# Second layer-norm deviations from VectorE to GpSimd, and all text gathers at the start, in a fused 16-sample vision-and-text block

## The chip, the cores and the metric

One core of one Trainium2 chip. The metric is the device time of one execution in microseconds. The engines are TensorE (PE in the profile), VectorE (DVE), ScalarE (ACT), GpSimd (POOL) and SyncE (SP), which issues DMAs.

## The reference

Sixteen samples, each of 384 rows of 256: 256 rows from an image, 128 rows from text.

```python
h = edges(gray(x))                                   # 256 x 256 a sample
h = concatenate([h, (U * s @ Vt)[x_txt]], axis=1)    # 128 text rows a sample
h = h + attention(layernorm(h))                      # 16 heads of 16, window of 128
h = h + ffn(layernorm(h))                            # 3/4 of the rows, by a router score, gelu(x @ w)
h = h + ssm(layernorm(h))                            # linear recurrence over the rows, in its eigenbasis
h = h + moe(layernorm(h))                            # shared expert + top 2 of 8 experts, d_ff 1024
```

Here `layernorm` is `(x - mean) / sqrt(var + 1e-5)`. The text rows are rows of a 25000 x 64 table `U`, picked by 128 ids a sample, times `s`, times `Vt`.

## The kernel before, in words

The work runs in a pipeline over blocks, one block for each sample b. While the attention of block b runs, the rest of the engines' time is filled with the head of block b+1 (edges, text, first layer norm, projections), the chain of block b-1 (feed-forward, recurrence, last layer norm, router, shared expert's first half) and the late part of block b-2 (shared expert's second half, the ranks of the rows in their experts' lists, and GpSimd's `dispatch`, six scatters of list entries to `slot_dram`). After block 15's late part a last stage runs the eight experts over chunks of 256 rows.

Each engine has its own program, written out by hand as `sequence(b, ...)`, and semaphores tie them. VectorE, ScalarE and TensorE go through 33 slots s a block. Slot s has one unit of attention, two heads of one row tile: TensorE makes the scores of unit s, VectorE takes their maximum (L1198), ScalarE the exponential (L842), TensorE transposes the probabilities of an earlier unit (L1696), ScalarE copies them out (L834). Scores of unit s wait for the exponential of unit s-2. To a slot belong other operations too, by constants: `TEXT = 3`, `TURN1 = 12`, `CONV = 15`, `RANK = 1`, `NT = 3`. Before block 0 stands a start in which every engine loads and prepares. Block 0 has `first=True` and interleaves the making of the eigenvalue powers (`powers(n)`, L1052 to L1063, slots 2 to 10).

A layer norm has four steps on VectorE: `statistics` (L1068, L1072), `deviations` (the reciprocal root by three Newton steps on 128 x 3 values, a row of small operations that each wait for the one before), `normalise` (L1093), and from there TensorE transposes. The chain of a block has three: the first has its `deviations` on VectorE (in `chain_start`, n = 0), the second too (slot `RANK + NT + 4` = 8, n = 1), the third on GpSimd (`chain_deviations(b, 2)`, L646 to L656). The second's `normalise` writes `xc` in slot 11, and TensorE's `turn_chain` (L1753) in slot 12 reads it. The head's layer norm has its `deviations` on GpSimd too.

GpSimd's `sequence` is a list in one order: `dispatch(b-2)` with a wait for its scatters to land, `direct_term`, `states`, the head's deviations, the chain's third deviations, `shared_residual`, the gather of the text rows of block b+2 (L609, L612), `residual`.

The text of block b+1: ScalarE copies the gathered rows `u_rows` into `ub` in slot 1 (L795), TensorE transposes them in slot 3 (L1621), VectorE's `make_text` scales them to `usT` in slot 4 (L1118), TensorE's `text` multiplies by `vt` in slot 5 (L1626), ahead of a part of the down-projection of block b-2 (L1781, slots 2 to 5, 7 and 8), and VectorE's `text_in` (L1124) copies the result in slot 6. The down-projection of slot 7 waits for that copy.

Buffers share rooms: `rot` lies over `k_hi` and `k_lo`, `cum` over `q_lo`, `st` over `xcT_lo`. The keys and queries are split into rounded parts and copied by DMA into `qs` and `ks`, stacked; each of the four pairs of heads has a semaphore `stacked[g]`. For block 0 SyncE issues the key transfers in `stack_first_keys` and ScalarE the query transfers.

Of the kernel before, what the change touches and what calls it, by code (L numbers as in the profile page):

```python
# [64 lines left out]
CHAIN_STEPS = 18 + 2 * ROOT_STEPS  # L65
# [15 lines left out]
def build(nc, t):  # L81
    with ExitStack() as ctx:
# [38 lines left out]
        id_col = sb("id_col", [P, 1], I32)  # L121
        u_rows = sb("u_rows", [P, R])
# [171 lines left out]
        u_gathered = dma_signal("u_gathered", 16)  # L294
        id_ready = signal("text_id_ready", 1)
# [69 lines left out]
        chain_pool_step = signal("chain_pool_step", LN_STEPS)  # L365
# [240 lines left out]
        def _(pool):  # L606
            def gather_text(b):
                pool.wait_ge(ub_ready.sem, ub_ready.at(b - 1, 1))
                pool.tensor_copy(id_col[:], ids[:, bass.ds(b, 1)]).then_inc(id_ready.sem, 1)  # L609
                pool.wait_ge(id_ready.sem, id_ready.at(b - 1, 1))  # L610
                pool.sem_inc(pool_go.sem, 1)
                pool.indirect_dma_start(u_rows[:], None, t["U"], bass.IndirectOffsetOnAxis(id_col[:, 0:1], axis=0)  # L612
                                        ).then_inc(u_gathered.sem, 16)

            pool.wait_ge(ids_loaded.sem, ids_loaded.at(0, 16))
            pool.indirect_dma_start(u_rows[:], None, t["U"], bass.IndirectOffsetOnAxis(ids[:, 0:1], axis=0)
                                    ).then_inc(u_gathered.sem, 16)
# [40 lines left out]
            def chain_deviations(b, n):  # L658
                chain_pool_step.steps = 0
                deviations(lnc, stats_ready, rstd_ready, chain_pool_step, b, n)  # L660
# [43 lines left out]
            def sequence(b, att, late, chain, head, ahead):  # L704
                if chain:
                    if late and att:
                        dispatch(b - 2)
# [10 lines left out]
                if ahead:  # L718
                    gather_text(b + 2)
# [4 lines left out]
            gather_text(1)  # L724
            residual(0)
            pool.wait_ge(slots_cleared.sem, slots_cleared.at(0, 48))
            sequence(0, True, False, False, True, True)
            pool.wait_ge(late_loaded.sem, late_loaded.at(0, NLATE))
            sequence(1, True, False, True, True, True)
            with pool.Fori(2, NB - 2) as b:  # L730
                sequence(b, True, True, True, True, True)
            sequence(NB - 2, True, True, True, True, False)
            sequence(NB - 1, True, True, True, False, False)
            sequence(NB, False, True, True, False, False)
# [253 lines left out]
        def _(dve):  # L988
# [270 lines left out]
            def chain(b, s, last):  # L1259
# [33 lines left out]
                if s == RANK + NT + 3:  # L1293
                    chain_rows(b, 1)
# [763 lines left out]
```

## Time and profile before

| | |
|---|---|
| median of 3 runs | 2039.92 us (2032.95 to 2041.56) |
| the profiled execution | 2041.56 us, its span 2039.8 us |
| busy of the span | PE 94%, DVE 68%, ACT 52%, POOL 36% |
| mean granted TensorE clock | 0.979 |
| start, until block 0 | to about 54 us |
| blocks 0 to 15, attention | to about 1345 us |
| late parts, then the experts | to the end |

Of the 2041.56 us the span holds 2039.8; 1.8 us lie around it. The chain that ended last is 70% TensorE, 13% VectorE, 9% issue, 3% GpSimd and 3% ScalarE. Times in rows are from the start of the span.

### The profile page before, as it was taken

Reading aid. Unit: us, or ns where it says so; the run is one execution under the profiler, and the core shown is the slowest. Engines: PE = TensorE matmul, PEld = TensorE weight load, DVE = VectorE, ACT = ScalarE, POOL = GpSimd, SP = SyncE. Lnnn points to the kernel's source line nnn. Section 1 sums busy time; section 2 is a strip of 40 time slices with the busy share of each in tenths; the row PEclk is TensorE's granted clock in tenths of the full one; section 3 lists DMA queues with packets and bytes.
Section 4 is the critical chain, followed back from the end, with each engine's and each line's share of the span. In section 5 each row is a group of like instructions: output and inputs, shape, how many; then the busy total and the mean of one; then the engine's idle time right before and its main releaser. Section 6 shows DMA issues by size and latency. Waiting matters only on the chain.

```text
span 2039.8 us, 45632 instructions
## 1 busy us (share of the span) xinstructions
PE 1915.3 (94%) x14119; PEld 1621.7 (80%) x14120; DVE 1380.8 (68%) x3947; ACT 1068.4 (52%) x2510; POOL 736.3 (36%) x1074
## 2 busy tenths in 40 slices
PE   5779999999999999999999999888999999999997
PEld 4557777777777777777777777667999999999997
DVE  5767777778777677777777777754665565555653
ACT  1545556555455565564555555531664564655653
POOL 2003333233333242333332432224455454545544
PEclk9879999999999999999999999988999999999999
DMA  4321121220211202212112021011542242323222
GB/s 133 92 49 50 31 71 32 54 66 28 55 54 32 70 28 58 62 31 55 53 33 70 23 63 45 18 58 36 167 89 45 43 90 46 86 45 90 47 44 41
DMA packets 81093, 116.59 MB, mean 57 GB/s; under 512 B 20964, under 2 KB 61508, under 8 KB 78724
## 3 DMA queue, kind: packets, MB, share of 16 engines
q1 hardware_dynamic: 54372, 84.16, 15.3%
q0 software_dynamic: 23360, 27.91, 8.4%
q10 hardware_dynamic: 3312, 3.94, 0.7%
q8 instruction: 22, 0.36, 0.1%
q14 instruction: 27, 0.22, 0.0%
HBM read 51.58 MB, written 26.71 MB: 38 GB/s over the span
## 4 chain that ended last, share of the span: by engine, by line
PE 70%; DVE 13%; issue 9%; POOL 3%; ACT 3%; ACTq 1%; SPq 0%; DVEq 0%; POOLq 0%; DMA 0%
PE ps L1960 14%; PE ps L1768 7%; PE ps L1781 5%; PE ps L1971 5%; PE ps L1972 5%; PE ps L1973 5%; PE ps L1639 4%; PE ps L1611 3%; PE ps L1696 3%; PE ps L1716 3%; PE ps L1687 2%; PE ps L1688 2%; PE ps L1758 2%; DVE mx L1198 2%; PE ps L1819 2%
## 5 line engine op out<-in xcount | busy, mean ns | idle before, releaser
L842 ACT ACTIVATE prob<-ps,mx 128x256 f32<-128x256 f32 (+1 forms) x768 | 296.3, 446 | 203.4 <-DVE mx L1198 186.4
L960 ACT ACTIVATE hid_hi<-ps,b 128x256 fp32r<-128x256 f32 x408 | 205.8, 505 | 276.2 <-PE ps L1960 276.2
L1198 DVE TENSOR_REDUCE mx<-ps 128x2 f32<-128x512 f32 (+1 forms) x384 | 228.0, 597 | 127.1 <-PE ps L1688 105.9
L1541 DVE TENSOR_TENSOR hid_lo<-hid_full,hid_hi 128x256 fp32r<-128x256 f32 x408 | 171.4, 426 | 144.6 <-ACT hid_full L963 140.7
L834 ACT ACTIVATE pT<-ps 128x512 f32<-128x512 f32 (+1 forms) x384 | 203.3, 535 | 107.8 <-PE ps L1696 84.0
L755 POOL DMA_INDIRECT result<-yb,idx_o x102 | 179.1, 1756 | 163.2 <-DVE yb L1558 146.7
L1971 PE MATMUL ps<-w_hi,hid_hi 128*128 128x256 f32 x816 | 230.0, 282 | 0.0
L1972 PE MATMUL ps<-w_lo,hid_hi 128*128 128x256 f32 x816 | 225.5, 276 | 0.0
L1973 PE MATMUL ps<-w_hi,hid_lo 128*128 128x256 f32 x816 | 225.3, 276 | 0.0
L1696 PE MATMUL ps<-ident,prob 128*128 128x128 f32 x1280 | 207.9, 277 | 6.2 <-ACT prob L842 6.1
L963 ACT ACTIVATE hid_full<-ps,b 128x256 f32<-128x256 f32 x408 | 206.2, 505 | 0.0
L1688 PE MATMUL ps<-ks,qs 96*128 96x512 f32 (+1 forms) x384 | 201.5, 525 | 0.0
L1696 PEld LDWEIGHTS ps<-ident,prob 128*128 128x128 f32 x1280 | 160.8, 143 | 45.4 <-ACT prob L842 12.9
L1781 PE MATMUL ps<-sw,hid 128*128 128x256 f32 x768 | 184.2, 385 | 2.6 <-ACT g L869 1.0
L1687 PE MATMUL ps<-mask_bf,ident_bf 128*128 128x512 bf16 (+1 forms) x384 | 136.7, 356 | 41.0 <-ACT prob L842 30.3
L699 POOL DMA_INDIRECT slot_rows<-pay,row_i x96 | 103.3, 1076 | 198.8 <-DVE tok L1391 174.3
L1960 PE MATMUL ps<-xg_hi,w_hi 128*128 128x256 f32 x816 | 165.1, 284 | 2.4 <-DVE xg_lo L1534 1.2
L1960 PE MATMUL ps<-xg_hi,w_lo 128*128 128x256 f32 x816 | 164.4, 283 | 0.0
L1960 PE MATMUL ps<-xg_lo,w_hi 128*128 128x256 f32 x816 | 164.4, 283 | 0.0
L1781 PEld LDWEIGHTS ps<-sw,hid 128*128 128x128 f32 x768 | 138.9, 190 | 31.6 <-issue 7.2
L1972 PEld LDWEIGHTS ps<-w_lo,hid_hi 128*128 128x128 f32 x816 | 153.4, 188 | 0.0
L1971 PEld LDWEIGHTS ps<-w_hi,hid_hi 128*128 128x128 f32 x816 | 153.3, 188 | 0.0
(312 smaller groups left out, 4292.3 us busy)
## 6 DMA issues: line engine op xcount, KB each, us to landing
w_raw<-in_w SPq DMA_DIRECT2D x16, 1024.0 KB
xin<-in_x SPq DMA_DIRECT2D x32, 384.0 KB, 3.7
ks<-k_hi SPq DMA_DIRECT2D x256, 48.0 KB, 2.1
qs<-q_hi SPq DMA_DIRECT2D x120, 96.0 KB, 2.2
ks<-k_lo SPq DMA_DIRECT2D x128, 48.0 KB, 2.1
xn_rows<-xc SPq DMA_DIRECT2D x16, 384.0 KB, 2.5
result<-h SPq DMA_DIRECT2D x16, 384.0 KB
qs<-q_lo SPq DMA_DIRECT2D x60, 96.0 KB, 2.2
```

What stands on the lines that cost most here:

```text
L834: act.activation(pT[:, u % TB, :, k0:2, :], ps[:, 2 + u % 2, :].rearrange("p (h k q) -> p h k q", h=2, k=2)[:, :, k0:2, :], ACT.Copy).then ...
L842: ins = act.activation(prob[:, s % PB, hh, w], ps[:, s % 2, hh * 2 * P + w.start:(hh + 1) * 2 * P], ACT.Exp, bias=mx[:, s % 2, hh:hh + 1])
L960: act.activation(hid_hi[:, f], ps[:, f % 4, 0:CHUNK], ACT.Gelu_apprx_tanh, bias=b1[half][:, f:f + 1])
L963: act.activation(hid_full[:, f % 4], ps[:, f % 4, 0:CHUNK], ACT.Gelu_apprx_tanh, bias=b1[half][:, f:f + 1]).then_inc(ehid_ready.sem, 1)
L1198: dve.tensor_reduce(mx[:, s % 2], sc, AX_X, ALU.max, negate=True).then_inc(max_done.sem, 1)
L1688: pe.matmul(dst, qs[:, r, m, i * P:(i + 1) * P], ks[:, r, :, m, keys], start=False, stop=True).then_inc(scores_done.sem, 1)
L1696: ins = pe.transpose(ps[:, 2 + u % 2, (2 * hh + k) * P:(2 * hh + k + 1) * P], prob[:, u % PB, hh, k * P:(k + 1) * P], ident[:])
L1781: ins = pe.matmul(tile_out(i), hid[:, f, i * P:(i + 1) * P], sw2[:, f], start=(f == 0), stop=(f == FB - 1))
L1960: ins = pe.matmul(ps[:, f % 4, 0:CHUNK], w[half][:, k, cols], x[:, k], start=(n == 0), stop=(n == len(terms) - 1))
L1971: pe.matmul(out, hid_hi[:, f, rows], w2_hi[half][:, f], start=(f == 0), stop=False)
L1972: pe.matmul(out, hid_hi[:, f, rows], w2_lo[half][:, f], start=False, stop=False)
L1973: ins = pe.matmul(out, hid_lo[:, f, rows], w2_hi[half][:, f], start=False, stop=(f == FB - 1))
```

## The change

It does four things. The second `deviations` of the chain go from VectorE (slot 8) to GpSimd, after `dispatch`; only in the sequence after the last attention block do they stay on VectorE, a slot earlier. The text rows of all sixteen blocks are gathered at the start into one buffer `u_all`, and the gather of each block goes, with its copy of ids and its waits. `make_text` moves from the head of VectorE's slot 4 to its end. And the scratch of `powers` moves from `st` to `rot`, with a wait for the stacked queries and keys of block 0 in slot 1 of that block; the split of the router weights moves from slot 15 of block 0 to the end of block 0, and the semaphore `shared_split` with it.

```diff
-CHAIN_STEPS = 18 + 2 * ROOT_STEPS
+CHAIN_STEPS = 18 + ROOT_STEPS
...
-        id_col = sb("id_col", [P, 1], I32)
-        u_rows = sb("u_rows", [P, R])
+        u_all = sb("u_all", [P, NB, R])
...
# GpSimd
-            def gather_text(b):
-                pool.wait_ge(ub_ready.sem, ub_ready.at(b - 1, 1))
-                pool.tensor_copy(id_col[:], ids[:, bass.ds(b, 1)]).then_inc(id_ready.sem, 1)
-                pool.wait_ge(id_ready.sem, id_ready.at(b - 1, 1))
-                pool.sem_inc(pool_go.sem, 1)
-                pool.indirect_dma_start(u_rows[:], None, t["U"], bass.IndirectOffsetOnAxis(id_col[:, 0:1], axis=0)
-                                        ).then_inc(u_gathered.sem, 16)
+            def gather_text(b, done):
+                pool.indirect_dma_start(u_all[:, b, :], None, t["U"],
+                                        bass.IndirectOffsetOnAxis(ids[:, b:b + 1], axis=0)
+                                        ).then_inc(done.sem, 16)
...
-            def sequence(b, att, late, chain, head, ahead):
+            def sequence(b, att, late, chain, head):
+                if late and att:
+                    dispatch(b - 2)
                 if chain:
-                    if late and att:
-                        dispatch(b - 2)
+                    if att:
+                        chain_deviations(b - 1, 1)
                     direct_term(b - 1)
                     states(b - 1)
...
-                if ahead:
-                    gather_text(b + 2)
...
-            gather_text(1)
+            for b in range(1, NB):
+                gather_text(b, u_gathered)
             residual(0)
...
# ScalarE
+            act.wait_ge(u_first.sem, u_first.at(0, 16))
             act.wait_ge(ub_zeroed.sem, ub_zeroed.at(0, 1))
...
-                act.wait_ge(u_gathered.sem, u_gathered.at(b, 16))
-                act.activation(ub[:, 0:R], u_rows[:], ACT.Copy).then_inc(ub_ready.sem, 1)
+                act.activation(ub[:, 0:R], u_all[:, bass.ds(b, 1), :], ACT.Copy).then_inc(ub_ready.sem, 1)
...
+            act.wait_ge(u_gathered.sem, u_gathered.at(0, 16 * (NB - 1)))
             sequence(0, True, False, False, True, first=True)
...
# VectorE, powers
-                dve.tensor_scalar(st[:, 0, 0:m], turn[:, 0, 0:m], re, None, ALU.mult)
-                dve.tensor_scalar(st[:, 1, 0:m], turn[:, 0, 0:m], im, None, ALU.mult)
+                dve.tensor_scalar(rot[:, 0, 0:m], turn[:, 0, 0:m], re, None, ALU.mult)
+                dve.tensor_scalar(rot[:, 1, 0:m], turn[:, 0, 0:m], im, None, ALU.mult)
...
-                dve.tensor_tensor(sw1_lo[:], sw1, sw1_hi[:], ALU.subtract).then_inc(shared_split.sem, 1)
+                dve.tensor_tensor(sw1_lo[:], sw1, sw1_hi[:], ALU.subtract)
...
-                dve.wait_ge(late_loaded.sem, late_loaded.at(0, NLATE))
                 link(dve.tensor_copy(rw_hi, rw[:]), setup_step, 0)
-                dve.tensor_tensor(rw_lo, rw[:], rw_hi, ALU.subtract)
+                dve.tensor_tensor(rw_lo, rw[:], rw_hi, ALU.subtract).then_inc(shared_split.sem, 1)
...
                 if s == RANK + NT + 3:
-                    chain_rows(b, 1)
+                    chain_rows(b, 1, last)
...
# VectorE, sequence
                     if first and s == 1:
                         eigenvalues()
+                        for pair in range(PAIRS):
+                            dve.wait_ge(stacked[pair].sem, stacked[pair].at(b, stacked[pair].per))
...
-                    if head and s == TEXT + 1:
-                        make_text(b + 1)
                     if chained and s != LAST_STATS:
                         chain(b - 1, s, not att)
                     if att and s == 2:
                         values_sum(b)
                     if att:
                         unit(b, s)
-                    if chained and s == RANK + NT + 4:
-                        dve.wait_ge(stats_ready.sem, stats_ready.at(b - 1, 2))
-                        deviations(lnc, rstd_ready, chain_step, b - 1)
...
+                    if head and s == TEXT + 1:
+                        make_text(b + 1)
                     if head and s == TEXT + 3:
                         text_in(b + 1)
                     if first and s == CONV:
-                        split_router()
                         split_shared()
...
             sequence(0, True, False, False, True, True, first=True)
+            dve.wait_ge(late_loaded.sem, late_loaded.at(0, NLATE))
+            split_router()
             sequence(1, True, False, True, True, True)
```

GpSimd's loop takes block 14 in as well, since it no longer differs; the semaphores `u_first` and `u_gathered` replace `u_gathered` and `id_ready`.

## Rows read from the trace of the kernel before

**Rows 1.** The page: work of the engines, and the chain that ended last by engine.
```profile
PE 1915.3 (94%) x14119; PEld 1621.7 (80%) x14120; DVE 1380.8 (68%) x3947; ACT 1068.4 (52%) x2510; POOL 736.3 (36%) x1074
...
PE 70%; DVE 13%; issue 9%; POOL 3%; ACT 3%; ACTq 1%; SPq 0%; DVEq 0%; POOLq 0%; DMA 0%
```

**Rows 2.** Timeline of VectorE in block 0: start us, us, engine, line, operation.
```profile
57.03 0.42 DVE L1198 TENSOR_REDUCE mx<-ps 128x2 f32<-128x256 f32 x1
...
80.85 0.68 DVE L1198 TENSOR_REDUCE mx<-ps 128x2 f32<-128x512 f32 x1
```

**Rows 3.** Timeline in block 0, SyncE's last key transfers and TensorE; idle before in brackets.
```profile
63.21 1.22 SPq L468 DMA_DIRECT2D ks<-k_lo  x2
...
66.01 0.39 PE L1687 MATMUL ps<-mask_bf,ident_bf 128*128 128x256 bf16 x1 [0.52 <-DMA ks<-k_lo]
```

**Rows 4.** Windows, block 0: us, busy by engine, granted clock, DMA share, GB/s.
```profile
81.00:100.00 19.00, 17.88 (x151) 13.13 (x149) 11.41 (x24) 13.67 (x30) 0.14 (x1) 0.99 0.04 6
```

**Rows 5.** Timeline, the router's split and the end of block 0.
```profile
86.75 0.18 DVE L1152 TENSOR_TENSOR rw_parts<-rw,rw_parts 128x16 fp32r<-128x16 f32 x1
...
126.42 0.56 DVE L1257 COPY hc<-h 128x768 f32<-128x768 f32 x1
...
126.79 0.37 PE L1687 MATMUL ps<-mask_bf,ident_bf 128*128 128x256 bf16 x1 [4.97 <-DMA ks<-k_lo]
```

**Rows 6.** Timeline of the start, GpSimd's gather and ScalarE's first exponential.
```profile
29.51 1.16 POOL L612 DMA_INDIRECT u_rows<-in_U,id_col  x1 [0.85 <-POOL id_col L609]
...
57.85 1.14 ACT L842 ACTIVATE prob<-ps,mx 128x128 f32<-128x128 f32 x4 [11.36 <-DVE mx L1198]
```

**Rows 7.** Timeline of VectorE, one block of the loop, slots 4 to 11.
```profile
714.02 0.33 DVE L1118 TENSOR_SCALAR usT<-ps,s_col 64x128 f32<-64x128 f32 x1
...
714.57 0.96 DVE L1285 TENSOR_TENSOR g<-g,xc 128x768 f32<-128x768 f32 x1
715.65 0.42 DVE L1198 TENSOR_REDUCE mx<-ps 128x2 f32<-128x256 f32 x1
...
720.67 0.21 DVE L1072 BATCH_NORM_AGGREGATE lnc<-lnc 128x2 f32<-128x6 f32 x2
...
724.78 0.69 DVE L1198 TENSOR_REDUCE mx<-ps 128x2 f32<-128x512 f32 x1
...
726.85 1.05 DVE L1093 TENSOR_SCALAR xc<-hc,lnc 128x256 f32<-128x256 f32 x3
```

**Rows 8.** Timeline of TensorE (PE) and its weight loads (PEld), the same block.
```profile
715.37 0.70 PE L1626 MATMUL ps<-vt,usT 64*128 64x256 f32 x2
...
719.60 1.59 PEld L1781 LDWEIGHTS ps<-sw,hid 128*128 128x128 f32 x8 [0.27 <-DVE h L1124]
...
723.87 0.58 PE L1688 MATMUL ps<-ks,qs 96*128 96x512 f32 x1
```

**Rows 9.** The chain that ended last, the same block: start us, us, what.
```profile
722.70 0.17 DVE lnc L1080
...
724.68 0.06 DVE lnc L1086
```

**Rows 10.** Timeline of GpSimd, the same block: last scatter, first and last of two `deviations`.
```profile
719.82 0.97 POOL L699 DMA_INDIRECT slot_rows<-pay,row_i  x1 [0.30 <-issue]
...
750.29 0.20 POOL L646 TENSOR_SCALAR ln<-ln 128x3 f32<-128x3 f32 x1 [6.71 <-DVE ln L1072]
...
754.06 0.20 POOL L656 TENSOR_TENSOR ln<-ln 128x3 f32<-128x3 f32 x1
...
757.56 0.20 POOL L646 TENSOR_SCALAR lnc<-lnc 128x3 f32<-128x3 f32 x1 [3.30 <-DVE lnc L1072]
...
761.86 0.20 POOL L656 TENSOR_TENSOR lnc<-lnc 128x3 f32<-128x3 f32 x1
```

**Rows 11.** All of `slot_rows`: ns min/median/max, first and last start us.
```profile
L699 POOL DMA_INDIRECT slot_rows<-pay,row_i x96: 957/972/2875, 220.8 to 1411.9; - x96
...
L585 SPq DMA_DIRECT2D table<-slot_rows x1: 326/326/326, 1414.1 to 1414.1; - x1
```

More of the change, by code:

```diff
@@ L293, in build @@
         ids_loaded = dma_signal("ids_loaded", 0)
-        u_gathered = dma_signal("u_gathered", 16)
-        id_ready = signal("text_id_ready", 1)
+        u_first = dma_signal("first_u_gathered", 0)
+        u_gathered = dma_signal("u_gathered", 0)
         ub_zeroed = signal("ub_zeroed", 0)
@@ L364, in build @@
         rstd_ready = signal("rstd_ready", 3)
-        chain_pool_step = signal("chain_pool_step", LN_STEPS)
+        chain_pool_step = signal("chain_pool_step", 2 * LN_STEPS)
         chain_step = signal("chain_step", CHAIN_STEPS)
@@ L606, in _ @@
         def _(pool):
[L607 to L613 removed]
+            def gather_text(b, done):
+                pool.indirect_dma_start(u_all[:, b, :], None, t["U"],
+                                        bass.IndirectOffsetOnAxis(ids[:, b:b + 1], axis=0)
+                                        ).then_inc(done.sem, 16)
             pool.wait_ge(ids_loaded.sem, ids_loaded.at(0, 16))
[L616 to L617 removed]
+            gather_text(0, u_first)
             pool.wait_ge(band_ready.sem, band_ready.at(0, 1))
@@ L658, in chain_deviations @@
             def chain_deviations(b, n):
-                chain_pool_step.steps = 0
+                if n == 1:
+                    chain_pool_step.steps = 0
                 deviations(lnc, stats_ready, rstd_ready, chain_pool_step, b, n)
@@ L722, in sequence @@
                     residual(b + 1)
-            gather_text(1)
+            for b in range(1, NB):
+                gather_text(b, u_gathered)
             residual(0)
             pool.wait_ge(slots_cleared.sem, slots_cleared.at(0, 48))
-            sequence(0, True, False, False, True, True)
+            sequence(0, True, False, False, True)
             pool.wait_ge(late_loaded.sem, late_loaded.at(0, NLATE))
[L729 to L734, printed above, removed]
-            sequence(NB + 1, False, True, False, False, False)
+            sequence(1, True, False, True, True)
+            with pool.Fori(2, NB - 1) as b:
+                sequence(b, True, True, True, True)
+            sequence(NB - 1, True, True, True, False)
+            sequence(NB, False, True, True, False)
+            sequence(NB + 1, False, True, False, False)
             def gather_rows(j, n):
@@ L1057, in powers @@
                 dve.scalar_tensor_tensor(out=turn[:, 0, n:n + m], in0=turn[:, 1, 0:m], scalar=nim,
-                                         in1=st[:, 0, 0:m], op0=ALU.mult, op1=ALU.add)
+                                         in1=rot[:, 0, 0:m], op0=ALU.mult, op1=ALU.add)
                 link(dve.scalar_tensor_tensor(out=turn[:, 1, n:n + m], in0=turn[:, 1, 0:m], scalar=re,
-                                                   in1=st[:, 1, 0:m], op0=ALU.mult, op1=ALU.add), setup_step, 0)
+                                                   in1=rot[:, 1, 0:m], op0=ALU.mult, op1=ALU.add), setup_step, 0)
                 dve.tensor_scalar(im, den, 2.0, None, ALU.mult)
```

## Prediction

> **What bounds the kernel now.** I read the page first, then the chain that ended last, then the timelines of one block of the main loop and of the first 130 us. The page gives TensorE 1915.3 us of work in a span of 2039.8, 94%, and gives it 70% of the chain that ended last [rows 1]. So over most of a block a vector operation that is left out saves nothing. What is worth reading is where the chain leaves TensorE. One such place is what the change aims at: in the block from 700 to 782 us the chain runs through the eleven small operations of the second `deviations`, from 722.70 to 724.74 [rows 9]. The other is the first 25 us of block 0, where VectorE works without an idle gap: from the reduce of unit 1 at 57.03 to that of unit 11 at 80.85 [rows 2], every engine follows it.
>
> **The change, part by part.**
>
> *A. A new wait at the start of block 0.* `powers` now writes its scratch into `rot`, which shares its room with `k_hi` and `k_lo`. So VectorE waits in slot 1, after `eigenvalues`, for all four pairs of stacked queries and keys. Behind that wait stand the reduce of unit 1, all of `powers` and the slots up to 11. The last two key transfers are issued from 63.21 to 64.43, and TensorE's wait for them ends at 66.01 [rows 3]. VectorE would have started its reduce at 57.03 [rows 2]; now it starts at about 66.0. That is 66.0 - 57.0 = 9.0 us. Before, the transfers ran beside `powers`; the work that hid them now stands behind them. Does it come back? Between 57.03 and 80.85 VectorE has no gap that could absorb it, and from 81 to 100 us TensorE is busy 17.88 of 19.00 us at a granted clock of 0.99 [rows 4], in an order that depends on those slots. I give nothing back: +9.0 us. A lower clock at the start of the dense stretch, after TensorE has idled longer, could add some; at half speed for 5 us it would be 2.5 us. I take 0 and keep 2.5 for the range.
>
> *B. The split of the router weights* moves from slot 15 of block 0 to the end of block 0, and TensorE's wait for `shared_split` at the start of block 1 now hangs on it. The two operations end about 0.4 us after they begin (the second takes 0.18). `chain_start` ends at 126.42 + 0.56 = 126.98, so the split ends at 127.4, and TensorE is ready at 126.79 [rows 5]: +0.6 us, once. In slot 15 the split was hidden by TensorE.
>
> *C. Sixteen gathers at the start.* GpSimd issues fifteen more in a row from 29.5 us on; one takes 1.16 us [rows 6], and with a gap of 0.3 between two they end near 51, and with the 2.2 us that a scatter needs from issue to the end of its wait [rows 11] all have landed before 54. ScalarE waits for all of them before its first exponential, which ran at 57.85 [rows 6]: hidden, by 4 us. If that cover were gone the cost would be what they overrun, behind which stands unit 0. The residual of block 0 moves some 20 us later; nobody reads it before the output projection of that block. In the loop the gather of each block goes, with its copy of the ids: GpSimd then waits for VectorE anyway, so 0.
>
> *D. The eleven operations go from VectorE to GpSimd* (14 there). VectorE: 722.70 to 724.74 falls out, 2.04 us [rows 9]. But what follows does not move up by as much. The next reduce, of unit 9, needs scores that TensorE starts at 723.87 and ends at 724.45 [rows 8]; it ran at 724.78 [rows 7]. So at most 0.33 us is gained there, and `xc` could be made at 726.5 in place of 726.85. GpSimd must have its result by then. Before it comes to this work it waits for its six scatters. The last one was issued at 719.82 [rows 10]. At the end of the run the last scatter began at 1411.9 and the transfer that waits for it was issued at 1414.1 [rows 11], so the wait ends 2.2 us after that issue: 722.0. The statistics are ready before, at 720.9 [rows 7]. The same 14 operations take from 750.29 to 754.26, 3.97 us, in one place and from 757.56 to 762.06, 4.50 us, in another [rows 10]. With 0.2 us to start, the result is there at 726.2 or at 726.7. I take the first, the nearer row: VectorE works from PSUM beside it, not on `xin` as it did beside the second. It is just in time: cost 0, cover 0.3 us.
>
> The Trainium skill speaks for the shorter row: SBUF — State Buffer, Who interferes with whom, says that GpSimd and VectorE share one pair of SBUF ports, and that a reduce never takes it while a one-tensor operation in a two-port mode or one with two SBUF inputs does. The trace agrees: the long row lies beside the scaling of `xin`. By that rule the sum stays as it is. The GPSIMD Engine Reference, Engine selection, speaks against the move: two-input elementwise work belongs on VectorE, GpSimd being about twice as slow. The trace agrees (3.97 against 2.04 us); by that the chain of small operations gets 1.9 us longer, which is rival 3.
>
> *E. `make_text` moves behind the work of slot 4.* TensorE's text matmul in slot 5 waits for it. `usT` was made at 714.02; it now comes after the reduce that ran at 715.65 [rows 7]. That reduce moves up by 0.25, and `usT` begins 0.35 later: 715.65 - 0.25 + 0.35 = 715.75, ending at 716.08. TensorE wanted it at 715.37 [rows 8], so it stalls, with the issue, for 0.8 us. Of this 0.27 comes back in slot 7, where TensorE had to wait for the text's copy [rows 8]. The rest, 0.55, pushes down-projection and scores: those of unit 9 end at 725.0 in place of 724.45, the reduce begins at 725.02 in place of 724.78, and everything behind it, `xc` included (727.1), comes 0.25 us later. GpSimd's result is there. So D and E together give +0.25 us in each block that has a head, a chain and late work, b = 2 to 14: 13 x 0.25 = 3.3 us. Block 15 has no text to make and gains D's 0.3. Block 1 runs no scatters, and its VectorE has the same order: 0. Bounds per block: -0.33, if TensorE does not feel E, and +0.8, if the stall comes back nowhere or GpSimd is 1 us late.
>
> **The sum.** 9.0 + 0.6 + 3.3 - 0.3 = 12.6 us. The profiled execution took 2041.56, so 2054.2; the median of the runs, 2039.92, is 1.6 lower, so 2052.5. About 0.5%, 10.2 us, is what a measurement of this kernel can tell from no change.
>
> **The rivals.**
> 1. *The loop gains a little, the start costs the same.* TensorE has slack that I don't see in slots 5 to 7, E costs nothing and each block gains 0.33: 9.6 - 14 x 0.33 = +5 us, 2045. For it: TensorE also waits in other places. Against: the down-projection runs back to back behind the text.
> 2. *Faster.* The chain that ended last is right as it stands, and all 2.04 us come off 14 blocks, since the reduces of two units no longer queue behind them and TensorE's later waits shrink too: 9.6 - 28.6 = -19 us, 2021. It decides from a gain of (9.6 + 10.2)/14 = 1.4 us a block. For it: the chain's rows. Against: TensorE's scores end at 724.45, a bound that does not care for VectorE.
> 3. *GpSimd becomes the bound.* The scatters' wait ends 1 us later, or the operations take 4.5 us and more, and the second `xc` waits for them in each block: 727.6, so +0.8 x 14 = 11, with the start 2061.
> 4. *The wait of A costs much less*, since its transfers land earlier or block 0 catches up by half: 2048.
>
> **How the numbers follow.** My forecast, with small shifts about it, 0.42; rival 1, 0.18; rival 2, 0.10; rival 3, 0.17; rival 4, 0.13. Slower by over 0.5% hold most of the forecast and all of rival 3: 0.55. The same hold rivals 1 and 4 and the rest of the forecast: 0.35. Faster is rival 2: 0.10. The range takes in rivals 1, 3 and 4 with the clock's 2.5 us and leaves rival 2 out: 2036 to 2063; the likeliest case's own is 2049 to 2057.
>
> **What would show it.** A: VectorE idle for some 9 us before its second reduce in block 0, released by `ks<-k_lo`, and every stamp from 81 us on later by that. B: TensorE's first matmul of block 1 released by VectorE's split. C: the first exponential not later than the reduce before it asks. D: GpSimd's operations on `lnc` ending before VectorE asks, and no idle time of GpSimd's making before the second `xc`. E: an idle gap of TensorE before the text matmul, ended by `usT`. The period of a block in the loop would be 0.25 us longer. The prediction is wrong if that period falls by over 1 us, or if the stamps at 81 us are not late.

## The result, and the profile after

The changed kernel took 2072.98 us (median of 4 runs, 2066.87 to 2074.26), the kernel before 2040.74 (median of 4). The ratio is 1.0166, with a 95% interval from 1.0152 to 1.0178: slower by 32 us, where 12.6 were forecast.

From the page of the changed kernel, to be set against [rows 1]: work of the engines, and the chain that ended last by engine.

```profile
PE 1918.9 (93%) x14039; PEld 1626.8 (79%) x14120; DVE 1358.2 (66%) x3782; ACT 1066.4 (51%) x2510; POOL 782.1 (38%) x1269
...
PE 63%; issue 12%; DVE 11%; POOL 9%; ACT 2%; DMA 1%; POOLq 1%; ACTq 1%; DVEq 0%
```

Summed over the execution, TensorE is busy 3.6 us more and VectorE 23 us less; GpSimd has gone from 3% to 9% of the chain. Where the 31.4 us between the two spans arise is read from the starts of the same instruction in both traces (VectorE's copy `hc<-h` at the end of each block, its operation on `xg` once per chunk in the experts): +21.7 us at the end of block 0 (126.42 before, 148.13 after), +21.1 at the end of block 15, +31.1 at the end of the experts. So there are two losses, one ahead of block 1 and one in a stage that the diff does not touch, and fifteen blocks that together cost nothing.

**The start.** Timeline of the changed kernel: GpSimd's first and last gather of the row of fifteen and its residual; TensorE's transposes of `xn`; ScalarE's copy of their result. Idle time before is in brackets with what ended it ("remote": no engine's instruction of that moment is known as the releaser).

```profile
28.43 0.97 POOL L607 DMA_INDIRECT u_all<-in_U,ids  x1 [0.16 <-issue]
...
46.06 0.94 POOL L607 DMA_INDIRECT u_all<-in_U,ids  x1 [0.30 <-issue]
47.13 2.08 POOL L629 TENSOR_TENSOR hbo<-h,bo_row 128x256 f32<-128x256 f32 x3
...
36.58 0.88 PE L1629 MATMUL ps<-ident,xn 128*128 128x128 f32 x6 [0.74 <-DVE xn L1090]
...
49.99 0.81 ACT L808 ACTIVATE xT<-ps 128x768 f32<-128x768 f32 x1 [19.07 <-remote]
```

The gathers do as predicted: 15 in a row, done by 47. But the transposes end at 37.46, and their semaphore, on which `xT` waits, rises at 49.97 (this is in the trace's semaphore events). Before, the same two times were 38.95 and 38.96. So for 12.5 us TensorE's record says that it has finished, and no other engine is told. The transposes' end is a modelled one, though; the Trainium skill, Perfetto Trace Analysis, Summary: the profiler window per engine type, says the same of every TensorE end. So what is shown here is a late signal, not whether the array itself stood still. I call it a held signal, whichever it is.

**Step A**, same timeline, slot 0 and 1 of block 0 (before: [rows 2, 3]):

```profile
74.09 1.22 SPq L467 DMA_DIRECT2D ks<-k_lo  x2
...
77.09 0.42 DVE L1194 TENSOR_REDUCE mx<-ps 128x2 f32<-128x256 f32 x1 [8.25 <-DMA ks<-k_lo]
```

**The loop**, the block that answers to [rows 7 to 10] (22 us later), VectorE, then TensorE's text matmul, then GpSimd:

```profile
744.29 1.02 DVE L1194 TENSOR_REDUCE mx<-ps 128x2 f32<-128x256 f32 x2 [1.53 <-PE ps L1684]
...
749.11 1.06 DVE L1090 TENSOR_SCALAR xc<-hc,lnc 128x256 f32<-128x256 f32 x3 [0.35 <-POOL lnc L651]
...
737.78 0.70 PE L1622 MATMUL ps<-vt,usT 64*128 64x256 f32 x2 [0.67 <-DVE usT L1115]
...
742.72 0.95 POOL L695 DMA_INDIRECT slot_rows<-pay,row_i  x1 [0.31 <-issue]
745.21 0.20 POOL L641 TENSOR_SCALAR lnc<-lnc 128x3 f32<-128x3 f32 x1 [1.54 <-DMA slot_rows<-pay,row_i]
...
748.88 0.19 POOL L651 TENSOR_TENSOR lnc<-lnc 128x3 f32<-128x3 f32 x1
```

E's stall is there, and GpSimd is late by 0.35 us. The reduce before it waited 1.53 us for TensorE's scores. This is a held signal too, and so was one that I had not read in the trace of before, in the same place in nearly every block: "721.71 ... [0.82 <-remote]" on VectorE, and 1.95 us on ScalarE.

**The experts.** One line of the down-projection, all its instructions: ns min/median/max, first and last start us. First the kernel before, then the changed one.

```profile
L1971 PEld LDWEIGHTS ps<-w_hi,hid_hi x816: 187/188/190, 1435.5 to 2025.5; 128*128 128x128 f32 x164
L1971 PE MATMUL ps<-w_hi,hid_hi x816: 276/276/369, 1435.5 to 2025.7; 128*128 128x256 f32 x164
```
```profile
L1967 PEld LDWEIGHTS ps<-w_hi,hid_hi x816: 190/192/192, 1457.2 to 2056.9; 128*128 128x128 f32 x164
L1967 PE MATMUL ps<-w_hi,hid_hi x816: 281/281/363, 1457.2 to 2057.0; 128*128 128x256 f32 x164
```

Each down matmul takes 4 to 5 ns more at a granted clock of 1.00 in both; the up matmuls (median 283) do not. With 48 in a chunk that is 0.2 us: the period of most chunks goes from 11.65 to 11.85 us, over some 50 chunks 10 us. No instruction differs. What differs is where the buffers lie: `u_all` takes 4,096 bytes a partition where `id_col` and `u_rows` took 288, so all that is allocated later lies 3,808 bytes higher. The experts' buffers (`xg_hi`, `w1_hi`, `w2_hi`, `hid_hi` and their rests) start at multiples of 64 bytes in the kernel before, and 32 bytes off such a multiple in the changed one.

### The profile page after: what moved, and what is told of

The parts are those of the page before. It is cut to its first block, busy times and chain, and to the rows that moved or that the text cites. A ratio compares the mean times of both kernels' runs of the same rounds, so it can differ in the third digit from the quotient of the medians.

```text
span 2071.2 us, 45656 instructions
## 1 busy us (share of the span) xinstructions
PE 1918.9 (93%) x14039; PEld 1626.8 (79%) x14120; DVE 1358.2 (66%) x3782; ACT 1066.4 (51%) x2510; POOL 782.1 (38%) x1269
## 4 chain that ended last, share of the span: by engine, by line
PE 63%; issue 12%; DVE 11%; POOL 9%; ACT 2%; DMA 1%; POOLq 1%; ACTq 1%; DVEq 0%
PE ps L1956 14%; PE ps L1764 7%; PE ps L1968 5%; PE ps L1969 5%; PE ps L1967 5%; PE ps L1635 4%; POOL slot_rows L695 4%; PE ps L1607 3%; PE ps L1692 3%; PE ps L1712 2%; PE ps L1684 2%; PE ps L1754 2%; PE ps L1815 2%; PE ps L1777 2%; PE ps L1749 2%
## 5 line engine op out<-in xcount | busy, mean ns | idle before, releaser
L1692 PEld LDWEIGHTS ps<-ident,prob 128*128 128x128 f32 x1280 | 160.7, 143 | 45.3 <-ACT prob L838 12.8
L695 POOL DMA_INDIRECT slot_rows<-pay,row_i x96 | 115.9, 1208 | 195.0 <-DVE tok L1387 170.5
L1969 PEld LDWEIGHTS ps<-w_hi,hid_lo 128*128 128x128 f32 x816 | 153.1, 188 | 0.0
```

Of the source, the lines that this page charges most:

```text
L1692: ins = pe.transpose(ps[:, 2 + u % 2, (2 * hh + k) * P:(2 * hh + k + 1) * P], prob[:, u % PB, hh, k * P:(k + 1) * P], ident[:])
L1969: ins = pe.matmul(out, hid_lo[:, f, rows], w2_hi[half][:, f], start=False, stop=(f == FB - 1))
```

## The experiments

A ratio is that to the kernel before as measured in the same round, with its 95% interval in brackets. Each "period" is the time from VectorE's `hc<-h` of one block to that of the next; "mean period" is that of the twelve from block 2 to block 14. Before: three 82.9, three 81.6, six 81.5, mean 81.87. Changed: one 83.3, one 81.3, ten 81.9, mean 81.97.

### One part at a time

**Part C alone, e1** (the hunks of the diff on `gather_text`, `u_all`, `u_first`, `u_gathered`, nothing else).

> Before plus part C alone: all sixteen gathers at the start into u_all, no gather in the loop; every buffer allocated after u_all moves up by 3,808 bytes. Theory 1 (C holds TensorE's completion signal): TensorE's transposes of xn end near 37.5 us, ScalarE's copy of xT starts only after GpSimd's last gather and its residual, near 50; the first exponential, 57.85 in before, comes at 69 to 70. That is 12 us at the start. Theory 2 (the gathers themselves are late): xT is copied near 38, and ScalarE's first exponential waits for the gathers' landing, at about 49 us, so it is not late at all: 0 to 1 us. On the experts stage: if the chunk period of 11.65 us goes to 11.85 here too, it comes with C (or with the place of the buffers that C moves) and adds 10 us. Theory 1 with it: 2062; theory 2 without: 2041.

Measured 2063.48 against 2039.71, ratio 1.0112 [1.0095, 1.0129]. `xT` is copied at 50.16, the first exponential starts at 69.15, every block is 12 us later and the experts' period is 11.85. That is theory 1, with the loss in the experts.

**The place of the buffers** by itself, e2:

```diff
         u_rows = sb("u_rows", [P, R])
+        sb("shift", [P, 952])
```

> Before plus an unused buffer of 3,808 bytes per partition in front of `spare`, so that every later buffer lies where the changed kernel has it; no instruction differs. Theory 1 (the place of the buffers sets the down matmuls' speed): the first 1,400 us are as before, the chunk period in the experts goes from 11.65 to 11.85 us, and the whole is 10 us longer, 2051. Theory 2 (it is something else of the change, say how ScalarE or GpSimd stand to TensorE there): period 11.65, 2041.

Measured 2048.02, ratio 1.0045 [1.0028, 1.0061]; down matmuls 281 and 286 ns mean, as in the changed kernel, and the loss grows evenly from -4.3 us at the first chunk to +4.9 at the last, 9.2 in all. Then with `[P, 960]` (e3) and `[P, 8]` (e17):

> As the run with 3,808 bytes, with 3,840 in its place, a multiple of 64; the expert buffers then start at multiples of 64 bytes, as in before, where with 3,808 they start at odd multiples of 32. Theory 1 (only the place modulo 64 bytes counts): period 11.65, 2041. Theory 2 (it is the place as such, or which larger piece of memory hid and w2 lie in): period 11.85, 2051.

Measured 2041.01 (10 runs, none over 2044.4), ratio 1.0007 [0.9997, 1.0017], period 11.65.

> Before plus an unused buffer of 32 bytes per partition in front of `spare`, so that every later buffer lies 32 bytes higher; no instruction differs. If what counts is whether the buffers start at a multiple of 64 bytes, 32 bytes do what 3,808 did: chunk period in the experts 11.85 in place of 11.65 us, 10 us in all, 2048 to 2051. If it took a shift across larger pieces of memory, the period stays at 11.65, 2040.

Four of its five runs took 2049.68 to 2050.66, ratio 1.0050 [1.0033, 1.0066]. The fifth, which is the profiled one, took 2039.08, with the down matmuls at 276. So 32 bytes cost about 10 us in four executions, as 3,808 do and 3,840 do not, which speaks for the place modulo 64 bytes. That these 10 us lie in the down matmuls too is not shown, as none of the four was profiled; and something else takes part that varied between executions of one program, which these runs do not name.

**Part A alone, e4** (the wait, and `rot` in place of `st`).

> Before plus part A alone: the scratch of powers in rot, and VectorE's wait for the stacked queries and keys in slot 1 of block 0. Theory 1 (the prediction's step A): VectorE's second reduce goes from 57.03 to about 66.0 us, all of block 1 to 15 is 9 us later and nothing of it comes back: 2050. Theory 2 (block 0 catches up by half or more): the slip is 9 us at 66 us and under 5 us at the end of block 0 at 127 us: 2045 or less. Experts stage: period 11.65 us, since no buffer moves.

Measured 2070.51, ratio 1.0151 [1.0133, 1.0170]: 20 us and more above both theories. In block 0 the slip against before is 7.9 us from the second reduce (65.06) on. It grows to 9.4 between 91.7 and 95.4 us, and keeps that to the end of the block. At that place TensorE has been busy for 0.08 of 2 us and then runs at the lower clock, where before has 1.00 for the same work (83 to 87 us). Windows of e4 (width; busy of TensorE, its weight loads, VectorE, ScalarE and GpSimd; granted clock; DMA share; GB/s):

```profile
91.00:93.00 2.00, 2.00 (x17) 1.41 (x21) 0.78 (x2) 1.48 (x4) 0.00 (x0) 0.54 0.04 13
93.00:95.00 2.00, 2.00 (x32) 1.50 (x25) 0.00 (x0) 0.99 (x4) 0.00 (x0) 0.60 0.01 2
```

The changed kernel does the same: 7.9 on top of C's 12.0, then 1.5 more, at a clock of 0.64 and 0.51 from 103 to 107 us. So block 0 ends as theory 1 says. What no theory had is that five blocks of the loop take 85.8 to 86.2 us. One of them, VectorE, TensorE, and windows of 2 us (columns as above):

```profile
652.88 0.42 DVE L1198 TENSOR_REDUCE mx<-ps 128x2 f32<-128x256 f32 x1 [3.10 <-remote]
...
653.68 3.15 PE L1783 MATMUL ps<-sw,hid 128*128 128x256 f32 x8 [2.99 <-DVE h L1124]
```
```profile
650.00:652.00 2.00, 0.69 (x12) 0.39 (x4) 0.00 (x0) 0.00 (x0) 1.56 (x2) 1.00 0.01 1
652.00:654.00 2.00, 0.32 (x1) 0.30 (x2) 1.12 (x4) 1.05 (x4) 0.00 (x0) 1.00 0.01 1
654.00:656.00 2.00, 2.00 (x7) 1.62 (x6) 1.24 (x7) 0.86 (x3) 0.00 (x0) 0.59 0.00 0
656.00:658.00 2.00, 2.00 (x6) 1.35 (x7) 0.28 (x1) 0.00 (x0) 0.00 (x0) 0.55 0.00 0
```

TensorE's scores end at 649.34, their signal rises at 652.85. VectorE's reduce, the copy of the text behind it and TensorE's own down-projection behind that wait for it. TensorE stands 3 us, and then runs nearly 4 us at 1.2 in place of 2.4 GHz: 4.5 us in all. In before the same scores end 5.27 us after the first scatter of the block, 0.15 into the fifth, and are signalled at once (718.24). Here they end 5.36 after it. Over twelve loop blocks of e4 the scores end 0.18 to 0.25 us into the fifth scatter. In the five slow blocks it is 0.21 to 0.25; of the others six have 0.18 to 0.22, and one has 0.24 with its signal 0.4 us late. So A costs 9.4 us by itself, and 21 more because TensorE's scores now end at the edge of the held stretch, where a few hundredths of a microsecond decide. The offset alone does not tell the slow blocks fully from the others.

### What holds TensorE's signal

**GpSimd busy, without a DMA, e5**: twenty additions ahead of its first residual.

> Before plus twenty elementwise additions on GpSimd (into buffers that nobody uses yet) ahead of its first residual: GpSimd is busy from 31.7 us to about 48 without a DMA. Theory 1 (what holds TensorE's completion signal is a long row of GpSimd's indirect DMAs): ScalarE's copy of xT starts within 0.1 us of the end of the transposes, near 39, as in before, and the first exponential comes at 58. Theory 2 (GpSimd being busy is enough): xT is copied only after GpSimd's residual, near 50, and the first exponential comes near 69.

2045.52 in its one run. The signal of the transposes comes at once (end 44.19, signal 44.20), so being busy is not enough: theory 1. But the transposes end 5.2 us later than in before, by something that neither theory had. Timeline of this run, VectorE's small operations in the start beside GpSimd's additions:

```profile
33.54 0.65 DVE L1086 TENSOR_SCALAR ln<-ln 128x3 int32<-128x3 int32 x1
34.22 0.65 DVE L1089 TENSOR_TENSOR ln<-ln 128x3 f32<-128x3 f32 x1
```

They take 0.17 each when GpSimd is idle.

**Gathers in groups, e6.** Part C, with a wait for their landing after every third:

```diff
             for b in range(1, NB):
                 gather_text(b, u_gathered)
+                if b % 3 == 0:
+                    pool.wait_ge(u_gathered.sem, u_gathered.at(0, 16 * b))
```

> The run with part C alone, but GpSimd waits after every third gather until it has landed. The sixteen gathers take longer, to about 56 us in place of 47. Theory 1 (the signal is held only once some five DMAs have been issued in a row): xT is copied near 38 and the row of gathers costs little; the first exponential then waits at most for the landings and the residual, at 58 to 60. Theory 2 (every indirect DMA holds the signal, however short the row): xT is copied in one of the pauses, up to 5 us late, or after the last of them, at 56 or later.

```profile
37.41 0.81 ACT L808 ACTIVATE xT<-ps 128x768 f32<-128x768 f32 x1 [6.59 <-PE ps L1630]
...
56.37 1.14 ACT L838 ACTIVATE prob<-ps,mx 128x128 f32<-128x128 f32 x4 [11.45 <-DMA u_all<-in_U,ids]
```

Theory 1: the row costs nothing now, though its last gather is issued 6 us later than in e1 (52.20 against 46.21). What the first exponential stands at is now ScalarE's wait for their landing, the one that the prediction weighed. (2052.22 in one run; the experts' 10 us are in it.) With the waits after the seventh and the fifteenth only, e18:

> Part C with the gathers in two rows of seven and eight and a pause for landing between. The signal of TensorE's transposes is due near 37.4, after the seventh gather has been issued from about 35.9 to 36.9, and lands by 38.4. If a row of more than five holds the signal until about 0.8 to 1 us after GpSimd's last issue, xT is copied at 37.7 to 38.4, not 37.4. In the second row the signals of the projections, due near 43 (its fourth gather) and 45.5 (its sixth), are told apart: the first comes at once, the second near the end of the row, at 49. If the number in a row does not count, all come at once, as with groups of three.

2047.65 in one run. The transposes end at 37.41, `xT` is copied at 38.78, 1.5 us after the seventh gather's issue ended (37.29); the expectation had 38.4 at the latest. In the second row the projections' signals are due at 42.51 (after its third gather) and 45.09 (after its fifth was issued at 43.99): the first comes at 42.52, the second at 50.07, 0.9 us after the last issue ended. So in this second row the hold sets in between the third and the fifth gather and lasts until 0.9 us after the end of the last issue.

**The scatters of the loop.** A pause in the dispatch, without A (e7) and with it (e8):

```diff
                 for k in range(2):
+                    if k:
+                        pool.wait_ge(slot_stored.sem, slot_stored.at(b, slot_stored.per // 2))
+                        pool.sem_inc(pool_go.sem, 1)
                     for i in range(NT):
```

> Before, with GpSimd waiting between the third and the fourth scatter of each dispatch until the first three have landed. Theory 1 (only a row of more than four or five holds TensorE's signals): VectorE's idle 0.8 us before the reduce at 721.71 and ScalarE's 1.95 before its copy at 721.83 vanish in all loop blocks; the time of a block falls by at most that 0.8 us, since TensorE is busy there without a gap: 2030 to 2041. Theory 2 (each scatter holds signals while it is issued): VectorE and ScalarE wait as before or longer, since the six scatters take 2 us more; 2041 to 2055.

> Part A alone with the same pause in the dispatch. Part A alone took 2070.5: 9.4 us at the start, and five blocks of the loop 4.4 to 4.7 us longer each, in which VectorE's reduce and with it the text's copy come 3 us late, released from outside the core's engines, during the scatters; TensorE stands 3.0 us and its granted clock falls to 0.55 for some 4 us. Theory 1 (these are TensorE's signals held by the row of six scatters, hit or missed by some tenths of a us): with the row broken the five stalls vanish: 2049. Theory 2 (they come from something else that A shifts, or the pause does not help): 2065 or more.

Measured 2047.88 (1.0049 [1.0034, 1.0065]) and 2062.56 (1.0114 [1.0074, 1.0154]). The five stalls of 3 us are gone, as theory 1 says: mean period 82.38 in place of 83.66. But theory 1 is not clean. Signals are held beside the second three scatters too, for 0.8 to 1.2 us: in one block of e7 those due at 721.95, 722.28 and 724.99 are seen at 722.73, 723.43 and 725.75, the first two while the row still runs. And a block gets 0.5 us longer. So a pause after three helps less with scatters than with gathers. e8 is also 13 us above theory 1. A's 9.4 us and e7's own loss of 8.7 would be 2057.3; the other 5 us are not explained, with e8's four runs spread over 14 us.

**The dispatch elsewhere**: behind `direct_term`, its wait behind `states`; without D (e13) and with it (e14).

> Before with the six scatters of a block between direct_term and states (about 731 us in the block of 712.95) and the wait for their landing behind states. GpSimd stands idle there for 8.0 us, waiting for cum. Theory 1 (the scatters hold TensorE's signals wherever they stand): VectorE's and ScalarE's waits at 721.7 vanish and like ones come at 736 to 740. If TensorE is then as well covered, a block is as before, 2036 to 2042; if its own work waits for a held signal, blocks are 1 to 4.5 us longer, 2055 or more. Theory 2 (the held signals were bound to that place in TensorE's program): no waits released from outside at 736 to 740, and 2030 to 2040.

> The same with part D: the second deviations stand ahead of the scatters and start as soon as the statistics are there, 720.9, and end near 725.0. Theory 1 (part D's 0.45 us a block comes from GpSimd being late, since it waits for the scatters): the second xc starts without a wait for GpSimd, near 725.9, and a block is 0.3 to 1 us shorter than with D alone. Theory 2 (D's 0.45 us come from the row of scatters standing 0.3 us otherwise to TensorE, not from xc): no gain against the run without D.

Measured 2087.65 and 2085.33, ratios 1.0231 and 1.0223 (±0.0017). Without D, timeline of one block:

```profile
761.21 0.97 POOL L699 DMA_INDIRECT slot_rows<-pay,row_i  x1 [0.30 <-issue]
763.29 0.38 ACT L854 ACTIVATE cxT<-ps 128x256 f32<-128x256 f32 x1 [3.57 <-remote]
763.33 0.69 DVE L1202 TENSOR_REDUCE mx<-ps 128x2 f32<-128x512 f32 x1 [2.40 <-remote]
763.72 1.13 PE L1707 MATMUL ps<-wo,cxT 128*128 128x256 f32 x4 [2.45 <-ACT cxT L854]
```

The held signals have moved with the scatters. They are longer and set in earlier here: ScalarE's copy waits for a transpose that ended at 758.31, during the third scatter, and is signalled at 763.26. The dispatch follows GpSimd's additions of `direct_term` directly; whether that is the reason is not tested. TensorE has no work queued that needs none of the held signals: it stands 2.45 us, and mean periods are 85.25 and 85.38, 3.4 and 3.5 us over before's. With the second deviations freed from the scatters, e14 gains nothing over e13, as its theory 2 says. In before TensorE works from 719.6 to 725 without a gap while the signals are held, so there the place of the dispatch makes the hold cheap.

### D and E, and the whole without A and C's costs

D alone is e9, E alone e10.

> Before plus part D alone: the second deviations on GpSimd behind the dispatch, make_text where it was. Theory 1 (the prediction's step D, without E): GpSimd has its result just in time and a block of the loop gets up to 0.33 us shorter: 2035 to 2040. Theory 2 (the scatters' wait ends a us later than foreseen, as in the changed kernel, where GpSimd ended 0.35 us after VectorE wanted it): the second xc waits and a block is 0 to 0.8 us longer: 2040 to 2051. Theory 3 (the held signals of TensorE meet another order of VectorE): single blocks longer by 4.5 us, with TensorE idle 3 us during the scatters.

> Before plus part E alone: make_text at the end of VectorE's slot 4. Theory 1 (step E): TensorE stands 0.7 us before the text matmul in each block with a head, gets 0.27 back, and a block is 0.3 to 0.6 us longer: 2044 to 2049. Theory 2 (TensorE's later waits take it up): 0 a block, 2040. Theory 3: the 0.5 us that TensorE is later relative to the scatters brings its signals into the part of the row in which they are held, and blocks get 4.5 us longer.

D alone: 2040.54, 1.0007 [0.9998, 1.0017]. E alone: 2041.28, 1.0009 [0.9999, 1.0019]. With D alone the second `xc` starts at 726.16 after 0.85 us of waiting for GpSimd, its scatters' wait having ended at 722.2; with E alone TensorE stands 0.66 before the text. Both have ordinary periods of 81.9, 0.45 longer than before's 81.5, and neither has the blocks of 82.9 that come three or four apart in before. In such a block TensorE's granted clock falls once, here near 690 (windows of before):

```profile
686.00:688.00 2.00, 1.98 (x15) 1.93 (x16) 2.00 (x4) 0.00 (x0) 0.00 (x0) 1.00 0.60 164
688.00:690.00 2.00, 1.47 (x7) 1.07 (x6) 1.81 (x15) 0.27 (x1) 0.00 (x0) 0.77 0.59 128
690.00:692.00 2.00, 2.00 (x8) 1.91 (x7) 1.75 (x10) 1.75 (x3) 0.00 (x0) 0.50 0.42 88
692.00:694.00 2.00, 2.00 (x11) 1.86 (x10) 1.78 (x9) 0.24 (x1) 0.00 (x0) 0.88 0.48 97
```

It follows an idle half microsecond of TensorE which the run with D has in the same place (busy 1.47 of 2.00 at 688) at a clock of 1.00. From 200 to 1330 us the clock falls four times in before (at 443, 689, 1017 and 1263 us, for 3.4 us each), once in the changed kernel and in e10, never in e9. Why stays open. The number also varies where the loop is as in before: three times in e2, once in e5. The 1.4 us of each are what D's or E's 0.45 a block are paid with.

**Mended**, e11: D and E, scratch in `st` without a wait, 32 bytes of padding behind `u_all`, ten of the gathers at 4 us; then the same without E, e12.

> Before plus D, E and a C that is placed otherwise: ten of the fifteen gathers right behind the first, at 4 us, while GpSimd waits for the band, the last five where the changed kernel has them; 32 bytes of padding behind u_all, so that all later buffers start at multiples of 64 bytes as in before; powers keep their scratch in st. Left out of the changed kernel are thus A and the three suspected costs of 12, 9.4 and 10 us. Theory 1 (those three are the whole difference): xT is copied near 37.4, experts' period 11.65, and the loop as in the changed kernel, 0 a block: 2036 to 2040. Theory 2 (the early row holds TensorE's first signal, due at 18.1 us, until 18 to 20 us, or the last five hold the one of 37.5): 2 to 12 us later at the first exponential.

> The run before without E: make_text at the head of slot 4. If E costs TensorE its 0.7 us in the changed kernel, a block of the loop is 0.3 to 0.6 us shorter than in the mended one, 2029 to 2034; if nothing of E reaches the end, the two are the same. The start and the experts as in the mended one.

Measured 2049.06 and 2049.10 (1.0051 and 1.0045, ±0.0017). Experts and loop are as foreseen (11.65; mean period 81.89 in both, so taking E out gains nothing next to D). The start is late, by 6.6 and 8.0 us at the end of block 0. TensorE's first matmul stands at 22.07 in e11 in place of 17.63, though what it waits for is set by 16.2, and its signal then comes at once. The 4.4 us lie ahead of it. TensorE's program opens with one increment of each semaphore, 109 in all, and in before they follow each other every 0.15 us until 17.37. In e11 they do so until 13.1, when the eighth gather of the early row is being issued. From there to 19.4, 2.3 us after the last issue of the row ended, most of them stand about 0.7 us each. The last is at 21.82, 4.45 late. e12 has the same from 12.8 to 19.2. No matmul has run by then, so here it is TensorE's increments that are slow and not the array. SyncE's DMA issues are uneven in the same stretch too (1.40 us for one that takes 0.43 in before). This is theory 2 in kind, the early row holding TensorE, though not at the signal that it named.

And with the gathers in groups of three, e15:

> The changed kernel without its three suspected costs: D and E as they are, no wait of VectorE in block 0 (scratch in st), the gathers in groups of three with a pause for their landing, and 32 bytes of padding behind u_all. The changed kernel took 2073. If the three costs (12 from the held signal, 9.4 from the wait, 10 from the place of the buffers) are all there is, 2073 - 31.4 = 2041.6; if one of them was hidden behind another, or D and E cost several us in the loop, 2046 or more.

Measured 2041.35 (10 runs), 1.0005 [0.9996, 1.0015]; the forecast from the three costs was 2041.6. The three costs add up to the whole difference.

**A wait for the residual** of block 0, e16:

```diff
+            pool.wait_ge(xn_ready.sem, xn_ready.at(0, 1))
             residual(0)
```

> Before with one wait more: GpSimd's residual of block 0 starts only when VectorE has written xn (36.5 us), so that it no longer runs beside the eleven small operations of VectorE's first deviations. The run with twenty additions showed these at 0.65 us each beside GpSimd, against 0.16 to 0.17 alone. Theory 1 (the same happens in before during its residual of 2.1 us): everything from xn on comes 1.3 to 1.7 us earlier, 2038. Theory 2 (the changed kernel's 1.5 us gain at the start came from elsewhere): 0.

`xn` starts at 36.13, in before at 36.95, in the changed kernel at 35.47. So about half of the changed kernel's 1.5 us comes from there (one small operation takes 0.17 in place of 0.70). The time is 2038.82 against 2040.05, 0.9993 [0.9983, 1.0003]: no measurable gain. No version tried beats the kernel before by more than the measurement can tell.

## Why the prediction was wrong, step by step

**A: the mechanism right, forecast 9.0, measured 9.4** alone, and it adds to C's: 12.0 + 9.4 = 21.4 of the 21.7 at the end of block 0. Nothing came back. That the number is so near is luck in part: the wait itself was 7.9, and 1.5 came from the lower clock at the start of the dense stretch, the item that the prediction named and put at 0. What A can also do, 21 us in the loop, it did only in e4, without D and E. In the changed kernel, where TensorE and the scatters stand otherwise to each other, no block has such a stall. The prediction had no such case.

**B: mechanism right, 0.6 forecast, about 1.6 measured, and it came back.** Timeline of the changed kernel:

```profile
148.72 0.57 DVE L1147 CAST rw_parts<-rw 128x16 fp32r<-128x16 f32 x1
149.33 0.65 DVE L1148 TENSOR_TENSOR rw_parts<-rw,rw_parts 128x16 fp32r<-128x16 f32 x1
...
150.07 0.37 PE L1683 MATMUL ps<-mask_bf,ident_bf 128*128 128x256 bf16 x1 [6.84 <-DVE rw_parts L1148]
```

The second took 0.18 in slot 15 [rows 5]; here GpSimd's residual runs beside it (148.29, 2.33 us). Block 1 gives it back: the shift is 21.7 before it and 20.9 after.

**C: this is the step that failed.** Its term in the sum is 0, and it measured 12.0 us. "Hidden, by 4 us" counted when the gathers end and when ScalarE asks for them, and e6 shows that this reckoning holds where nothing else happens. The cost was 12 us in e1, since the row holds TensorE's signal for the transposes. In the whole kernel it was the same. The prediction asked who waits for the gathers, and not what they do to work beside them. A trace of it was to be had: in nearly every block of before's loop, two waits of 0.8 and 2.0 us beside the scatters end "remote", just after the last of them. One of them, VectorE's idle 0.8 us before 721.71, lies in the very stretch of [rows 7], and I took no notice of it.

The Trainium skill, SBUF — State Buffer, Who interferes with whom, says that TensorE and ScalarE wait on nobody at SBUF's ports, and DMAs contend with no compute engine. These rows do not contradict it, as they show a late signal and no port; but whoever concludes from it that GpSimd's DMAs leave TensorE's work alone is off by 12 us here. The same section's rule that a VectorE operation with two SBUF inputs contends with GpSimd's reads agrees with 0.65 for 0.17 us in e5. The trace has 0.65 for the form with one SBUF input as well.

**No step at all: 10 us in the experts.** The sum has no term for the place of the buffers: `u_all` was costed as a transfer and never as 3,808 bytes in front of everything else. This is as large as A. Runs e2 and e3 show it with no instruction changed.

**D: cover of 0.3 us forecast, 0.35 us late in fact.** The fourteen operations took 745.21 to 749.07, 3.86 us (forecast 3.97). The size that was off is the scatters' wait: the six issues took 8.9 us from the first start to the last end (before 7.85), as single scatters of a row took 0.95 to 1.68 us; no run shows on what that depends. The wait ended at 745.0, about 1 us later than 722.0 plus the shift. That is rival 3's mechanism, with a wait of 0.35 us before `xc` where rival 3 had 0.8.

**E: a stall of 0.8 forecast, 0.67 measured.** D and E together: +0.25 a block forecast. An ordinary block got 0.45 longer, in e9, e10 and together alike, and all but one of the clock's falls vanished: +0.1 in the mean period, 1.3 us over the twelve. So "3.3 us" came out near by luck, by two misses against each other.

The sum was 9.0 + 0.6 + 3.3 - 0.3 = 12.6. It is 9.4 (A) + 12.0 (C) + 9.7 (place of the buffers), with B, D and E together near 0, = 31.1 of the 31.4 between the spans. All four rivals were cases of A, D and E; none touched the two terms that were missing.

## What to carry to other kernels

Ask of a moved or lengthened row of GpSimd's indirect DMAs which of TensorE's results are due while it runs, and who needs them; a row costs little where TensorE has work queued that waits for none (before, 719 to 722 us) and costs as long as it holds them where it does not (12 us in e1, 3.4 us a block in e13). A pause after every third gather removed the hold (e6, e15). Waits in a trace that no instruction explains are worth a look before anything is moved next to them. And a buffer whose size changes moves every later one: keep later buffers at the same place modulo 64 bytes, or measure what a dummy buffer costs, before any other explanation is sought for a stage that the diff does not touch.

## What the runs showed of the hardware

- In a row of GpSimd's indirect DMAs, TensorE's semaphore increments reach others late, by up to 12.5 us. The hold set in during the third DMA of the row in e13, about 0.2 us into the fifth in e4, between the third and the fifth in e18's second row and at the eighth in e11, so a number in the row is no rule. Most increments came 0.6 to 1.5 us after the row's last issue ended, and in e1 and in the changed kernel 0.8 us after the residual directly behind it; in e7 and in the changed kernel's loop some came while the row still ran. VectorE's and ScalarE's increments in the same stretches come at once. With gathers a pause for landing after each three avoids it; with scatters only in part.
- In e11 and e12 TensorE's own increments, without any matmul, stood about 0.7 us each in place of 0.15 in such a row.
- The down-projection's matmuls of 128x256 take 281 in place of 276 ns and their weight loads 192 in place of 188, where all of the experts' buffers start 32 bytes off a multiple of 64 (changed kernel, e2). The up-projection's do not change. With the same offset by another shift, one execution of five did not show it (e17).
- VectorE's operations on 128x3 values take 0.65 us beside GpSimd's additions with two SBUF inputs (e5), and 0.17 alone.
- TensorE's granted clock fell to its lower level for nearly 4 us after a stop of 3 us (e4, loop) and after one of 2 us (e4, block 0), and in before for 3.4 us after a stop of 0.5, near 689 us.
